# One VectorE sum of the two preceding y of a cell, shared by both halves and the edge, in a wavefront scan

### What is the reference?

```python
def scan(x, w1, b1, w2, b2, w_y):              # L0 and L3; w1 is [2*128, 256]
    g = x.reshape(64, 1024, 128)
    for ci, ni, nm, nc in spiral:              # 1024 cells, from the centre outward
        local = g[:, ci, :]
        neigh = (g[:, ni, :] * nm[None, :, None]).sum(axis=1) / nc     # 2 to 4 neighbours
        u = concatenate([local, neigh], axis=-1)
        y_sc = tanh(u @ w1 + b1) @ w2 + b2
        g = g.at[:, ci, :].set(local + y_sc[:, None] * w_y[None, :])
    return g

def attention(x, Wq, bq, Wk, bk, Wv, bv):      # L1 adds gamma * out + x, L2 out + x
    q, k, v = x @ Wq + bq, x @ Wk + bk, x @ Wv + bv
    return softmax(q @ k.T) @ v
```

### What does the change do?

In levels 1 to 29 one `tensor_reduce` adds, for each cell with two neighbours in the level before, their two y (neighbouring cells of that level in PSUM) into a new SBUF tile `pair_sum`. It isn't done for each half. The cells with one such neighbour are added as before (`ALONE`). The others then take `pair_sum` once in each half, and the edge takes it once, times 4/3, for both halves. The order becomes: pair sum, alone cells of the first half, later cells of the first half, edge of both halves; then alone and later cells of the second half. Before, it was edge, first half, second half, edge again, first half again, second half again. Other levels keep their order.

```diff
+PAIRED = range(1, SIDE - 2)
+PAIR, ALONE, LATER_CELLS, EDGE = range(4)
+
+def paired_cells(lv):
+    first, again = ({column + m: source + m for _, _, column, source, n in turn for m in range(n)}
+                    for turn in step_terms(lv, last_steps))
+    ((column, a, b), steps, n), = runs([(c, first[c], again[c]) for c in sorted(again)])
...
+    return column, a, b, n
+
+def paired_ops(lv):
+    column, a, b, n = paired_cells(lv)
+    alone = [(0, ALONE, h, 0, a - column, None, column) for h in (FIRST_HALF, SECOND_HALF) if column]
+    ops = [(0, PAIR, None, column, a, b, n), *alone[:1]]
+    ops += [(1, LATER_CELLS, FIRST_HALF, column, None, None, n - 1),
+            (1, EDGE, BOTH_HALVES, column + n - 1, None, None, 1)]
+    return ops + alone[1:] + [(1, LATER_CELLS, SECOND_HALF, column, None, None, n - 1)], len(ops)
+
 def step_ops(lv):
+    if lv in PAIRED:
+        return paired_ops(lv)
...
+    pair_sum = sb("pair_sum", [P, WIDE])
...
+        def two_of(y, first, k):
+            return bass.AP(tensor=y.tensor, offset=y.offset + IMAGES * first, ap=[y.ap[0], [1, IMAGES * k], [IMAGES, 2]])
+
+        def add_paired_terms(n, lv, start):
+            for before, what, halves, column, a, b, k in STEP_OPS[lv]:
+                columns = slice(IMAGES * column, IMAGES * (column + k))
+                if what == PAIR:
+                    nc.vector.tensor_reduce(pair_sum[:, columns], two_of(y_ps(lv - 1), b, k), AX_X, ALU.add
+                                            )._wait_ge(y_done, done(n, lv - 1)).then_inc(terms_added, 1)
+                    continue
+                if what == ALONE:
+                    steps, f = steps_of(lv - 1, a, k, halves), 1.0
+                else:
+                    steps = pair_sum[:, columns].unsqueeze(1).broadcast_to([P, halves.stop - halves.start, IMAGES * k])
+                    f = 4.0 / 3.0 if what == EDGE else 1.0
+                step = add_step(pre[lv % 2][:, halves, columns], steps, f, ready_of(lv, column, k, halves))
+                if before:
+                    step._wait_ge(terms_added, start + before)
+
         def add_terms(n, lv):
...
+            if lv in PAIRED:
+                add_paired_terms(n, lv, start)
+                return
```

More of the change, by code:

```diff
@@ L395 @@
 EDGES_LATER = range(SIDE, 56)
+PAIRED = range(1, SIDE - 2)
[4 more added lines that the diff above has]
+    ((column, a, b), steps, n), = runs([(c, first[c], again[c]) for c in sorted(again)])
+    assert steps == (1, 1, 1) and n > 1 and column + n == len(MEMBERS[lv]) and n + column == len(first) and a == b + 1
+    assert [factor(c) for c in MEMBERS[lv]] == [1.0] * (column + n - 1) + [4.0 / 3.0]
+    return column, a, b, n
[6 more added lines that the diff above has]
+    return ops + alone[1:] + [(1, LATER_CELLS, SECOND_HALF, column, None, None, n - 1)], len(ops)
 def step_ops(lv):
+    if lv in PAIRED:
+        return paired_ops(lv)
     turns = [[[t for t in turn if (t[1] == 1.0) == inside] for inside in (False, True)]
```

### What did one profiled run look like?

One profiled execution on the slowest core, in us unless ns is written; L12 is line 12 of the kernel. 1 busy time (PEld: TensorE's weight loads), 2 busy tenths in 40 slices (PEclk: granted clock), 3 DMA queues, 4 the chain that ended last, 5 costly groups with the idle time before them and its releaser, 6 DMA issues.

```text
span 830.8 us, 16344 instructions; the slowest of 8 cores (824.8 to 830.8 us)
## 1 busy us (share of the span) xinstructions
PE 775.6 (93%) x4114; PEld 515.2 (62%) x4114; DVE 583.6 (70%) x2260; ACT 558.6 (67%) x1338; POOL 461.4 (56%) x1188
## 2 busy tenths in 40 slices
PE   2779999999998999999999999999998899999998
PEld 1667787789843444444555554545447678877875
DVE  2877676668775777777777777776469767656664
ACT  4366777437765888878888888888644667764433
POOL 2889675542002565556555555555867987755310
PEclk9899999999998999999999999999998999999999
DMA  7100000000000000000000000000000000001112
GB/s 230 10 1 2 2 2 2 1 2 9 2 20 15 15 14 15 15 14 9 8 14 15 15 14 16 15 14 2 2 0 2 2 1 2 2 2 39 52 52 64
DMA packets 18155, 14.78 MB, mean 18 GB/s; under 512 B 6544, under 2 KB 14736, under 8 KB 18064
## 3 DMA queue, kind: packets, MB, share of 16 engines
q1 hardware_dynamic: 17200, 13.22, 6.0%
q10 hardware_dynamic: 864, 0.53, 0.3%
HBM read 5.22 MB, written 4.33 MB: 11 GB/s over the span
## 4 chain that ended last, share of the span: by engine, by line
PE 80%; POOL 6%; DVE 5%; issue 3%; ACT 3%; DMA 2%; SPq 0%; DVEq 0%; POOLq 0%; ACTq 0%
PE psum L1733 14%; PE psum L1609 14%; PE psum L1562 11%; PE psum L1617 7%; PE psum L1692 6%; POOL near L826 4%; PE psum L1577 4%; PE psum L1713 4%; PE psum L1740 3%; PE psum L1739 3%; PE psum L1737 3%; PE psum L1755 3%; PE psum L1770 3%; ACT hidden L1402 2%; DVE pre L1131 2%
## 5 line engine op out<-in xcount | busy, mean ns | idle before, releaser
L1402 ACT ACTIVATE hidden<-pre,reach 128x40 f32<-128x40 f32 (+14 forms) x488 | 143.9, 342 | 156.1 <-DVE pre L1131 133.4
L980 POOL TENSOR_TENSOR probs_low<-probs,probs_high 128x512 fp32r<-128x512 f32 x128 | 164.9, 1288 | 138.9 <-DVE probs_high L1272 138.8
L1245 DVE TENSOR_REDUCE top<-psum 128x1 f32<-128x1024 f32 x128 | 156.2, 1225 | 67.0 <-PE psum L1713 65.1
L1609 PEld LDWEIGHTS psum<-hidden,w_wide 128*128 128x128 f32 x984 | 135.3, 190 | 71.0 <-ACT hidden L1402 66.0
L946 POOL TENSOR_TENSOR near<-near,state 128x8 f32<-128x8 f32 (+4 forms) x458 | 97.2, 231 | 144.4 <-DVE state L1191 140.2
L1609 PE MATMUL psum<-hidden,w_wide 128*128 128x128 f32 (+1 forms) x984 | 158.2, 283 | 16.8 <-ACT hidden L1402 15.1
L1468 ACT ACTIVATE probs<-psum 128x512 f32<-128x512 f32 x256 | 138.4, 594 | 37.2 <-PE psum L1692 36.1
L1474 ACT ACTIVATE psum<-psum,top 128x1024 f32<-128x1024 f32 x128 | 139.4, 1089 | 26.9 <-DVE top L1245 26.9
L1562 PE MATMUL psum<-near,w_sum 128*128 128x32 f32 (+8 forms) x728 | 109.7, 288 | 8.1 <-POOL near L823 3.9
L1617 PE MATMUL psum<-idle 128*128 128x512 bf16 x348 | 103.5, 389 | 3.9 <-ACT state L1347 3.9
L1737 PE MATMUL psum<-probs_high,v_high 128*128 128x512 f32 x128 | 102.3, 799 | 0.0
(11 more groups left out here) (129 smaller groups left out, 1157.4 us busy)
## 6 DMA issues: line engine op xcount, KB each, us to landing
kq<-kq SPq DMA_DIRECT2D x29, 128.0 KB, 2.2
state<-x_cells SPq DMA_DIRECT2D x7, 512.0 KB, 10.8
y_cells<-state SPq DMA_DIRECT2D x7, 512.0 KB, 3.2
kq<-shift_row SPq DMA_DIRECT2D x61, 4.0 KB
state<-x_cells SPq DMA_DIRECT2D x2, 256.0 KB, 14.8
y_cells<-state SPq DMA_DIRECT2D x2, 256.0 KB, 2.6
kq<-kq_more SPq DMA_DIRECT2D x3, 128.0 KB, 2.2
w_own<-L_conv_w ACTq DMA_DIRECT2D x2, 128.0 KB, 9.5
```

The costliest lines, as they stand in the source:

```text
L980: nc.gpsimd.tensor_tensor(probs_low[n % 2][:], probs[u % PROBS], probs_high[n % 2][:], ALU.subtract)._wait_ge(probs_rounded, n + 1).then_i ...
L1245: nc.vector.reduce_max(top[i % 2][:, m:m + 1], rows_ps(i, m)[:], AX_X, negate=True)._wait_ge(rows_ready, MT * i + m + 1).then_inc(row_max, 1)
L1402: nc.scalar.activation(hidden[lv % 2][h][:, 0:wide], pre[lv % 2][:, h, 0:wide], ACT.Tanh, scale=reach[n][:, h:h + 1])._wait_ge(terms_added ...
L1609: mm = nc.tensor.matmul(y_ps(lv)[:, 0:streamed], w2_wide[n][h][:], hidden[lv % 2][h][:, 0:streamed], start=(h == 0), stop=(h == HALVES - 1 ...
```

### What were the times without the change?

| what | value |
|---|---|
| measured time, median of 3 runs | 839.67 us (839.38 to 904.5) |
| time of the profiled execution | 832.49 us |
| its span, slowest core | 830.8 us |
| PE busy | 775.6 us (93%) |
| DVE busy | 583.6 us (70%) |
| ACT busy | 558.6 us (67%) |
| POOL busy | 461.4 us (56%) |
| chain that ended last, by engine | PE 80%, POOL 6%, DVE 5%, issue 3%, ACT 3%, DMA 2% |
| granted TensorE clock, cores | 0.988 to 0.992 |

### What was expected?

Each level was taken as bound by a ring of VectorE, ScalarE and TensorE; a shorter addition chain saves about 2.4 us a scan, 4.8 in two, taken as 4.5, giving 835.2 us, range 831 to 840.5.

### Did it help?

The kernel now needs 3.0% more time.

| what | before | after |
|---|---|---|
| measured time, median | 839.52 us (4 runs, 830.92 to 904.5) | 860.96 us (4 runs, 857.5 to 867.49) |
| ratio to before | | 1.0301, 95% interval 1.0225 to 1.0377 |
| profiled execution, slowest core's span | 830.8 us | 859.1 us |
| spans of the eight cores | 824.8 to 830.8 us | 849.2 to 859.1 us |
| mean granted TensorE clock of the cores | 0.988 to 0.992 | 0.949 to 0.988 |

The change made the kernel 3% slower. One of the four runs of each kernel was in a slower state (904.5 and 867.49 us) and is left out of the ratio; the others lie at 830.92 to 839.67 us before and at 857.5 to 860.98 after.

The account below looks back on a forecast made before the run.

Parts of the forecast that it names:

- The additions between y and tanh bound a level: Level as a ring of VectorE, ScalarE and TensorE: additions start at 53.10 us, first tanh at 53.91, putting 0.81 us on it.
- The additions' new chain takes 0.71 us: Before the first tanh: pair sum 0.36 us, later cells 0.15, edge 0.17, semaphore 0.03; 0.10 us less than before.
- The reduction of 192 values: Pair sum for 12 cells on VectorE: about 1 ns a value over 160 ns, so 0.36 us.
- Levels 6 to 9 gain nothing, GpSimd sets the pace: From about level 6 to 9 TensorE waits for GpSimd's sums, so what those levels gain is lost there.
- the five first: First five levels of a scan, with 14 pairs in the first levels: a gain counted at 0.06 us each.
- levels 10 and 11, counted at 0.14: Part of the scan's estimate of six levels that gain 0.14 us each.
- Later levels give 2.1 us a scan, 4.5 in all: Six levels at 0.14 us, seven at 0.18; with five first, about 2.4 a scan, 4.8 in two, taken as 4.5.
- TensorE's idle products take the gain of every second level from 16 on: From about level 16 every second level ends in idle products (0.86 us) right up to the step; gain there nil.
- The strongest way to the other side is a reduction that is dear by the group: Pair sum: if groups cost extra, 192 values take 0.3 us more, ring grows 0.2 in some 40 levels; 848 us.

### Why was the prediction wrong?

**Main cause.** The kernel was forecast at 835.2 us and took 860.96, because VectorE's additions waited for GpSimd. The sum of the two y was put in SBUF, and the other operand of the additions that read it, `ready`, is in SBUF too. On VectorE such an addition doesn't get through while a GpSimd operation on SBUF runs, and GpSimd is busy with sums of up to 1.5 us for much of these levels. An 88-column addition that takes 0.23 us alone took 1.45, ending 0.1 us behind GpSimd's sum, and a 16-column one 1.48. Over 58 levels the three additions of a level that read the sum waited some 28.5 us. With the sum in PSUM instead and nothing else changed the kernel took 829.99 us, against 830.5 for the kernel before in the same session (ratio 0.9988, 0.997 to 1.0006) and 860.96 as changed in an earlier one. Before the change one operand of every addition between y and tanh was in PSUM, and none of these additions took over 0.29 us. With GpSimd's sums cut to at most 0.55 us and the pair sum left in SBUF, the longest addition that reads it fell from 1.53 to 0.54 us.

The Trainium skill, page "SBUF — State Buffer", section "SBUF: two separate sides", has this rule: VectorE and GpSimd share a pair of SBUF ports, held exclusively for a whole instruction, and a VectorE operation with two SBUF inputs contends for it with a GpSimd operation that reads SBUF. The trace agrees: 1.45 us beside a GpSimd sum, 0.23 us without, and 149 to 166 ns for each of the 58 8-column additions with one PSUM operand.

**"The additions between y and tanh bound a level": right.** A level was taken as a ring of VectorE, ScalarE and TensorE, each waiting for the one before. The additions stood at 0.81 us in it, ahead of the first tanh, and most of what was added there reached the end: a needless 8-column addition per level with two SBUF operands cost 19.5 us (849.98 us), the same with one in PSUM 5.4 us (835.92 us). Of the difference of 14.1 us the operation's own waiting is 13.5 us on the slowest core.

**"The additions' new chain takes 0.71 us": the step that failed.** It was summed from durations of operations that read one operand from PSUM, and used for two operations that read both from SBUF. The durations themselves were good. The reduction of 192 values was put at 0.36 us and took 0.36. With the sum in PSUM, the chain of the level with 12 pairs took 0.76 us, not 0.71, against 0.81 before: half the gain that was counted on. As changed it took 1.96 us where GpSimd ran. The trace of the kernel before had a sign of it. VectorE's own sums of two SBUF operands didn't follow their widths while GpSimd ran (in the stretch from 30 to 60 us; count, busy us, mean ns):

```profile
L826 DVE TENSOR_TENSOR near<-state,near 128x48 f32<-128x48 f32 x1 | 0.5, 525 | 0.0
...
L826 DVE TENSOR_TENSOR near<-state,near 128x64 f32<-128x64 f32 x1 | 0.3, 266 | 0.0
```

With GpSimd's sums cut short the 48-column one took 236 ns.

**"Levels 6 to 9 gain nothing, GpSimd sets the pace": right, but the stretch is wider.** With the sum in PSUM TensorE's products in level 12, for which GpSimd's chain is waited, came 27.70 us after the first addition of level 1 (62.52 - 34.82 us on core 7), to the hundredth what they took before (62.22 - 34.52). So the first 11 levels gave nothing, among them the five first, counted at 0.06 us each, and levels 10 and 11, counted at 0.14.

**"Later levels give 2.1 us a scan, 4.5 in all": the sizes were too large.** With the sum in PSUM the stretch from those products to the first addition of level 30 took 34.89 us, not 36.17: 1.28 us. Levels 1 to 29 of the second scan took 62.43 us, not 63.87: 1.44 us. Together that is 2.7 us on that core, of 4.5. That TensorE's idle products take the gain of every second level from 16 on was right: from the first addition of level 17 to that of level 18 both kernels took 2.13 us, and from 19 to 20 too. The levels between gained 0.08 to 0.15 us, where 0.18 was counted. Of the whole time 0.5 us remain (829.99 against 830.5), with an interval from a gain of 2.5 us to a loss of 0.5.

**"The strongest way to the other side is a reduction that is dear by the group": the wrong rival.** The reductions took 0.19 to 0.42 us, as estimated. 848 us was named for it; the loss came from the readers of the result, and was larger.

**The clock** was not in the sum at all. Where the ring stalls, TensorE idles: in levels 1 to 29 of the first scan the slowest core had a granted clock of 0.77, with TensorE busy for 66.7 of 76 us, and from there to the attention 0.86, where the cores of the kernel before had 0.94 to 0.99 and then 1.00. A core that nearly kept its clock grew by 21.8 us, this one by 33.1. That the clock fell because of the waits is borne out by its return to 0.983 to 0.992 once the sum was in PSUM. How large the loss would be at an unchanged clock on the slowest core was not tried by itself; the 21.8 us of the other core are the nearest measure.

### What carries over to other kernels?

When VectorE's operation loses its PSUM operand, look at what GpSimd does at that time: its cost isn't its own duration any more but up to that of GpSimd's longest operation (here 1.5 us for an addition of 0.17). A scratch result on a latency chain is best left in PSUM if a bank half is free, though it then gains only what the shorter chain gives. In the trace, look for operations of one shape with very different durations, and lay GpSimd's timeline beside them: such a wait counts as busy time, so neither idle time nor the waits between engines show it.

### What did the runs show of the hardware that was not expected?

- The wait was paid by each VectorE addition anew, not once for a burst. Between two GpSimd sums back to back (58.99 to 61.99 us) one addition got through, ended at 60.62, and the next waited for the second sum until 62.03. More small operations with two SBUF operands mean more waits.
- The wait hardly depended on the width of VectorE's addition: 8 columns took 490 ns in the mean instead of 158, 88 columns 553 instead of 242.
- Eight cores that run one program came out of the same stalls with different clocks, 0.949 to 0.988 in the mean, and 849.2 to 859.1 us. The measured time is that of the slowest.
